# K and V of the earlier tokens, two chunks at a time, by seven half-size products

## The edit

Two chunks of tokens, a and b, are taken as one pair. With x as a 2 x 2 block matrix of half the features each (its rows a and b) and the weights of K and V as another, the four results K_a, V_a, K_b and V_b come from seven products of half depth (Strassen's form with fewer sums) in place of eight. Because the sums mix tokens, each token is multiplied by its own norm ahead of the sums: the norms are spread over the partitions by a matmul with ones, and VectorE scales x with them. VectorE makes four sums of x per pair, GpSimd once four sums of the weights. ScalarE keeps three partial sums out of PSUM, VectorE adds three of the results. One pair stays as before (its chunks are projected plainly); eleven go by seven products. W_down's eight pieces are loaded twice, once only to be summed, and once to be coded in the own stage. Buffers are laid out anew, so that the block of the core's own tokens takes the place of staged pieces, and the split of W_p comes after G.

```diff
+def quarters(q):
+    a, b = chunks_of(q)
+    return [("pk", a), ("pv", b), ("pv", a), ("pk", b)]
+PRODUCTS = ("P1", "P2", "P6", "P7", "P5", "P3", "P4")
+SUMS = {0: [0, 1, 16], 1: [2, 3, 4], 2: [5, 6, 7], 3: [17], 4: [8, 9], 5: [10, 11], 6: [14, 15], 7: [12, 13], 8: [18, 19],
+        9: [20, 21], 10: [22], 11: [23]}
+CODES = {3: [0, 1], 4: [2, 3], 5: [4, 5], 6: [6, 7], 8: [12, 13], 9: [10, 11], 10: [14, 15], 11: [8, 9]}
+LATE_CODES = list(range(2 * PER_MAT, PIECES))
...
 TensorE
+        def multiply(q, dst, block, other, start=True):
+            for k in range(2):
+                mm = passes(dst[:], lambda a: x_parts(q)[:, a, block, k * P:(k + 1) * P], lambda b: other(b, k), start and k == 0, k == 1)
+            mm.then_inc(product_done, 1)
+        def spread_norms(q):
...
+            pe.matmul(norm_bank(q)[:, 0:2 * P], ones_r[:], norms_diagonal[:].rearrange("p c t -> p (c t)"), start=True, stop=True,
+                      skip_group_check=True).then_inc(norms_spread, 1)
+        def pair(q):
+            last_a, last_b = chunks_of(q - 1)
+            pe.wait_ge(xlo_ready, x_split(q) - 1)
+            pe.wait_ge(x_scaled, q)
+            multiply(q, bank_y(q), A11, k_rows(0))
...
+                pe.wait_ge(quarter_added, added(q - 1, K_A))
+            multiply(q, bank_x, A12, k_rows(2))
+            if q + 1 < PAIRS:
+                spread_norms(q + 1)
+            add_to_state(last_a)
+            pe.wait_ge(xlo_ready, x_split(q))
+            pe.wait_ge(snapshot_taken, snapshot(q, "P1"))
+            pe.wait_ge(tlo_ready, 2)
+            multiply(q, bank_y(q), S2, of_t(T2), start=False)
...
+                pe.wait_ge(quarter_added, added(q - 1, K_B))
+            multiply(q, bank_z, S3, of_t(T3))
+            add_to_state(last_b, range(1))
+            pe.wait_ge(snapshot_taken, snapshot(q, "P6"))
+            multiply(q, bank_y(q), S1, of_t(T1), start=False)
+            add_to_state(last_b, range(1, KT))
+            pe.wait_ge(snapshot_taken, snapshot(q, "P5"))
+            multiply(q, bank_y(q), S4, v_rows(2), start=False)
+            pe.wait_ge(quarter_added, added(q, V_B))
...
+            multiply(q, bank_z, A22, of_t(T4), start=False)
-        for c in range(FIRST, PREFIX):
-            pe.wait_ge(xlo_ready, c - FIRST + 1)
-            project("pk", K_, c)
-            project("pv", V_, c)
-            for _ in range(2 if FIRST < c < FIRST + 4 else 1):
-                add_to_state(added)
-                added += 1
...
+        for q in range(1, PAIRS):
+            pair(q)
...
         own_transposed("k", w_kv[:, K_], 0)
+        add_to_state(PREFIX - 2)
+        own_transposed("k", w_kv[:, K_], 1)
         add_to_state(PREFIX - 1)
...
 ScalarE
             if n < WQ:
-                act.wait_ge(bank_full, len(EARLY))
+                act.wait_ge(piece_coded, len(CODE_ORDER) - len(LATE_CODES))
                 dst = x_own[:, 0, ks, :]
...
+        for q in range(1, PAIRS):
+            if q > 1:
+                silu_of(q - 1, K_B)
+            keep(q, "P1", of_p1_p5)
+            if q > 1:
+                high_of(q - 1, K_B)
+            silu_of(q, K_A)
+            high_of(q, K_A)
+            if q + 1 < PAIRS:
+                split_x(q + 1)
+            keep(q, "P6", of_p6)
+            if q + 1 < PAIRS:
+                split_combined(q + 1)
+            if q + 2 < PAIRS:
+                square_x(q + 2)
+            if q == PAIRS - 1:
+                for t in SUMS[q]:
+                    sum_piece(t)
+            keep(q, "P5", of_p1_p5)
+            if q < PAIRS - 1:
+                sum_piece(SUMS[q][0])
+            silu_of(q, V_B)
+            high_of(q, V_B)
...
+            silu_of(q, V_A)
+            high_of(q, V_A)
+            if q == PAIRS - 1:
+                for n in range(2):
+                    split_late(XO + n)
+        silu_of(PAIRS - 1, K_B)
+        high_of(PAIRS - 1, K_B)
...
-        function_of(("q", 0))
-        for n in range(2):
-            split_late(WP + n)
-        for m in range(1, KT):
+        for m in range(KT):
             function_of(("q", m))
         for m in range(KT):
             function_of(("g", m))
+        for n in range(2):
+            split_late(WP + n)
...
 VectorE
+        def scale_x(q):
...
+            norms = norm_bank(q)[:, 0:2 * P].rearrange("p (c t) -> p c t", c=2).unsqueeze(2).broadcast_to((P, 2, KT, P))
+            dve.tensor_tensor(raw, raw, norms, ALU.mult).then_inc(x_scaled, 1)
+        def combine_x(q):
...
+            dve.tensor_tensor(s1, a22, a21, ALU.add).then_inc(combined, 1)
+            dve.tensor_tensor(s3, a11, a21, ALU.subtract).then_inc(combined, 1)
+            dve.wait_ge(combined, 4 * q - 3)
+            dve.tensor_tensor(s2, s1, a11, ALU.subtract).then_inc(combined, 1)
+            dve.wait_ge(combined, 4 * q - 1)
+            dve.tensor_tensor(s4, a12, s2, ALU.subtract).then_inc(combined, 1)
...
+        for q in range(1, PAIRS):
+            if q > 1:
+                add_up(q - 1, K_B)
+                low_part(quarters(q - 1)[V_A])
+                low_part(quarters(q - 1)[K_B])
+            add_up(q, K_A)
+            if q + 1 < PAIRS:
+                scale_x(q + 1)
+                combine_x(q + 1)
+            low_part(quarters(q)[K_A])
+            if q + 1 < PAIRS:
+                low_x(q + 1)
...
+            for t in CODES.get(q, [])[:1]:
+                code_piece(t)
+            add_up(q, V_B)
+            if q + 1 < PAIRS:
+                low_combined(q + 1)
+            for t in CODES.get(q, [])[1:]:
+                code_piece(t)
+            low_part(quarters(q)[V_B])
...
-        ffn_scales()
+        for n in range(2):
+            low_late(XO + n)
...
+            for t in range(TT):
+                dve.tensor_scalar(diagonals[:, t, :], ident[:], rms_own[:, t:t + 1], None, ALU.mult).then_inc(diagonal_ready, 1)
+        add_up(PAIRS - 1, K_B)
+        low_part(quarters(PAIRS - 1)[V_A])
+        low_part(quarters(PAIRS - 1)[K_B])
...
 GpSimd
         rms_of(0, FIRST, 1)
+        combine_weights()
+        rms_of(FIRST, FIRST + 2, 2)
+        for q in range(1, PAIRS):
+            norms_of(q)
```

More of the change, by code:

```diff
@@ L50 @@
 LN_EPS = 1e-5
+NORM_FLOOR = 1e-30
 QUANT_EPS = 1e-8
@@ L71, with product, quarter, added @@
 ORDER_COLUMNS = {use: n + 1 for n, use in enumerate(BY_COLUMNS)}
+OWN_RING = [("n", 0)] + OWNED
+ORDER_OWN = {use: n for n, use in enumerate(OWN_RING)}
+PRODUCTS = ("P1", "P2", "P6", "P7", "P5", "P3", "P4")
+A11, A12, A22, S1, S2, S3, S4 = range(7)
+T1, T2, T3, T4 = range(4)
+K_A, V_B, V_A, K_B = range(4)
+def product(q, name):
+    return len(PRODUCTS) * (q - 1) + PRODUCTS.index(name) + 1
+def quarter(q, which):
+    return 4 * (q - 1) + which + 1
+def added(q, which):
+    return 3 * (q - 1) + (K_A, V_B, K_B).index(which) + 1
+def snapshot(q, name):
+    return 3 * (q - 1) + ("P1", "P6", "P5").index(name) + 1
+def x_split(q):
+    return 1 + 2 * q
 def scaled(use):
@@ L82, in parts_of_chunk, with summed, coded, first_load @@
     return max(ORDER_SPLIT[kind, c] for kind in kinds)
[L85 to L108, removed]
+STREAM = RESIDENT + SPARE
+CODED_FROM = [STREAM + 1, STREAM + 2]
+LOADS = ([(t, t) for t in range(8)] + [(16, STREAM)]
+         + [(8, 0), (9, 1), (10, 2), (11, 3), (14, 0), (15, 1), (12, 4), (13, 5), (8, 4), (9, 5)]
+         + [(t, STREAM) for t in range(2 * PER_MAT + 1, PIECES)]
+         + [(t, STREAM + 1 + t % 2) for t in range(2 * PER_MAT, PIECES)])
+SUMS = {0: [0, 1, 16], 1: [2, 3, 4], 2: [5, 6, 7], 3: [17], 4: [8, 9], 5: [10, 11], 6: [14, 15], 7: [12, 13], 8: [18, 19],
+        9: [20, 21], 10: [22], 11: [23]}
+CODES = {3: [0, 1], 4: [2, 3], 5: [4, 5], 6: [6, 7], 8: [12, 13], 9: [10, 11], 10: [14, 15], 11: [8, 9]}
+LATE_CODES = list(range(2 * PER_MAT, PIECES))
+SUM_ORDER = [t for q in range(PAIRS) for t in SUMS[q]]
+CODE_ORDER = [t for q in CODES for t in CODES[q]] + LATE_CODES
+SUMMED_IN = {0: 2, 1: 7, 2: 11}
+CODED_FROM = {0: 3, 1: 8}
+def summed(t):
+    return SUM_ORDER.index(t) + 1
+def coded(t):
+    return CODE_ORDER.index(t) + 1
+def first_load(t):
+    return min(n for n, load in enumerate(LOADS) if load[0] == t)
+def last_load(t):
+    return max(n for n, load in enumerate(LOADS) if load[0] == t)
+def earlier_in_slot(n):
+    return [i for i in range(n) if LOADS[i][1] == LOADS[n][1]]
+def freed_in(n):
+    t = LOADS[n][0]
+    uses = SUMS if last_load(t) != n else CODES
+    return min((q for q in uses if t in uses[q]), default=PAIRS)
+def loads_at(q):
+    return [n for n in range(len(LOADS)) if earlier_in_slot(n) and freed_in(earlier_in_slot(n)[-1]) == q]
+def build(nc, x_first, x_rows, x_pairs, x_own_t, x_own_rows, w_vk, w_late, w_ffn, out):
     ctx = ExitStack()
@@ L174, in build, with x_parts, combined_raw, slot_of_piece @@
     t32 = sb("t32", [P, T_SLOTS, D], F32)
[L175 to L179, removed]
+    of_p1_p5 = sb("of_p1_p5", [P, D], F32)
+    of_p6 = sb("of_p6", [P, D], F32)
     below = sb("below", [P, PIECE], F16)
```

(226 more changed lines are left out.)

301 lines of the change are left out of this document (201 added, 100 removed).

## What the kernel has to compute

```
xn = x * rsqrt(mean(x*x) + eps)               # x: 4096 tokens x 512
q, k, v = silu(xn Wq'), silu(xn Wk'), silu(xn Wv');  g = sigmoid(xn Wg')
o = causal linear attention of q, k, v        # state: 512 x 512, sum of k' v
x = layernorm(x + (o * g) Wp')
wu, wg, wd = ternary(W_up), ternary(W_gate), ternary(W_down)
   # ternary(w): s = mean|w| + 1e-8;  clip(round(w / s), -1, 1) * s
out = layernorm(x + (silu(x wu') * (x wg')) wd')
```

## The kernel as it stood

| what | before |
|---|---|
| median of 3 runs | 411.0 us (409.5 to 411.29) |
| profiled execution, its own time | 409.37 us |
| span of its slowest core | 407.6 us |
| TensorE busy | 400.8 us, 98% of the span |
| ScalarE busy | 200.2 us, 49% |
| VectorE busy | 192.5 us, 47% |
| GpSimd busy | 37.8 us, 9% |
| mean granted TensorE clock, slowest core | 1.0 |
| DMA | 35.98 MB, 88 GB/s |

### Profiler output for the unedited kernel

The page is one execution under the profiler, slowest core; times in us unless marked ns, Lnnn a source line. Parts: engine busy times, 40 slices in busy tenths (PEclk is TensorE's granted clock), DMA queues, the critical chain, the costliest instruction groups (busy, mean ns, idle before and its releaser), DMA issues.

```text
span 407.6 us, 5053 instructions; the slowest of 8 cores (406.7 to 407.6 us)
## 1 busy us (share of the span) xinstructions
PE 400.8 (98%) x1946; PEld 309.1 (76%) x1946; DVE 192.5 (47%) x288; ACT 200.2 (49%) x355; POOL 37.8 (9%) x83
## 2 busy tenths in 40 slices
PE   8999999999999999999999999999999999999994
PEld 7888888888888888888888888888888944444453
DVE  3435222266742387633587646364325443224473
ACT  4769565745776537676454336544211542223300
POOL 1020000031000040020220000000002200000021
PEclk9999999999999999999999999999999999999999
DMA  8999731015663045561210032100000000000011
GB/s 192 308 254 324 264 104 51 2 51 186 227 202 111 0 141 173 204 206 59 96 51 2 1 103 60 45 0 2 0 2 0 2 2 0 0 2 0 1 53 51
DMA packets 10968, 35.98 MB, mean 88 GB/s; under 512 B 1216, under 2 KB 1472, under 8 KB 10816
## 3 DMA queue, kind: packets, MB, share of 16 engines
q1 hardware_dynamic: 10944, 35.66, 28.0%
HBM read 34.60 MB, written 1.05 MB: 87 GB/s over the span
## 4 chain that ended last, share of the span: by engine, by line
PE 97%; DMA 1%; ACT 1%; DVE 0%; POOLq 0%; issue 0%; POOL 0%; ACTq 0%
PE work L332 47%; PE state L332 23%; PE state L493 13%; PE work L500 6%; PE work L342 3%; PE state L342 3%; PE state L500 1%; DMA raw_first<-x_first 1%; PE work L466 1%; PE work L435 0%; ACT y L674 0%; ACT w_kv L544 0%; ACT x_early L541 0%; POOLq L960 0%; ACT yT L679 0%
## 5 line engine op out<-in xcount | busy, mean ns | idle before, releaser
L332 PE MATMUL work<-w_kv,x_parts 128*128 128x512 f32 x576 | 134.5, 389 | 0.0
L332 PEld LDWEIGHTS work<-w_kv,x_parts 128*128 128x128 f32 x576 | 108.1, 188 | 22.4
L738 DVE TENSOR_TENSOR kv_parts<-t,kv_parts 128x512 fp32r<-128x512 f32 x56 | 38.7, 691 | 89.4 <-ACT kv_parts L590 89.4
L332 PE MATMUL state<-kv_parts 128*128 128x512 f32 x336 | 80.2, 389 | 0.0
L332 PEld LDWEIGHTS state<-kv_parts 128*128 128x128 f32 x336 | 63.1, 188 | 13.1
L582 ACT ACTIVATE t<-work,rms 128x512 f32<-128x512 f32 x52 | 35.7, 687 | 72.4 <-PE work L332 65.9
L493 PE MATMUL state<-yT,codes 128*128 128x512 f16 (+1 forms) x352 | 57.4, 321 | 0.0
L493 PEld LDWEIGHTS state<-yT,codes 128*128 128x128 fp8e4 x352 | 29.2, 98 | 26.3
L590 ACT ACTIVATE kv_parts<-t 128x512 fp32r<-128x512 f32 x56 | 35.4, 633 | 4.5 <-PE state L332 2.8
L765 DVE SCALAR_TENSOR_TENSOR codes<-stage,thr,below 128x1024 fp8e4<-128x1024 f32 x24 | 30.8, 1284 | 0.9
L882 DVE SCALAR_TENSOR_TENSOR h<-silu_u,ffn_scale,state 128x512 f32<-128x512 f32 x16 | 12.0, 747 | 29.5 <-PE state L493 27.5
(11 more groups left out here) (106 smaller groups left out, 375.0 us busy)
## 6 DMA issues: line engine op xcount, KB each, us to landing
x_raw<-x_chunks SPq DMA_DIRECT2D x24, 512.0 KB, 6.4
stage<-w_ffn SPq DMA_DIRECT2D x24, 512.0 KB, 5.3
late<-w_late SPq DMA_DIRECT2D x6, 512.0 KB, 3.6
raw_vk<-w_vk SPq DMA_DIRECT2D x8, 256.0 KB, 6.9
raw_first<-x_first SPq DMA_DIRECT2D x4, 256.0 KB, 6.5
x_raw<-x_first_rows SPq DMA_DIRECT2D x2, 512.0 KB, 10.2
late<-x_own_t SPq DMA_DIRECT2D x2, 512.0 KB, 15.4
rows_own<-x_own_rows SPq DMA_DIRECT2D x1, 1024.0 KB, 18.3
```

The source lines that it names most:

```text
L332: mm = pe.matmul(dst, lhs(a), rhs(b), start=start and n == 0, stop=stop and n == 2, skip_group_check=True)
L738: dve.tensor_tensor(parts_of(use, 1), slot32(use)[:, 0:cols], parts_of(use, 0).bitcast(F32), ALU.subtract).then_inc(lo_ready, 1)
```

## Expected

TensorE was taken to bound the kernel where the change acts, with VectorE nearly filling the shorter period. 411 - 13.5 (products) + 3 (loop) + 4 (own-stage boundary) + 2 (opening and W_p) gave about 406 us, range 399 to 413.

## Timing with the edit

Slower: a run takes 4.0% more time than it did.

The changed kernel is slower: 426.2 and 426.9 us in the two executions that are compared, a ratio of 1.0405 to the kernel before (95% interval 1.0376 to 1.0435; before, 409.4 to 411.3 us over the same runs). In a part of the executions, of both kernels and of the experiments, two or more cores ran at a lower granted clock (0.81 for 100 us and more in the traces that hold it) and are left out everywhere: "cores at full clock" are those with a mean granted clock over 0.95, from all executions of a kernel.

A forecast was written before the change was run, and what follows sets the result against it.

The forecast's parts named there:

- the path through the pairs and the stage edges: Whole kernel: eleven pairs lose about 13.5 us; 3 us returned for the loop, 4 and 2 us added for stalls.
- VectorE's loop: Pairs that code two pieces: 14.0 us of operations plus a wait for ScalarE, near 16 us; about 3 us given back.
- The products' saving: TensorE in the pairs: 16.3 us falls to about 15.1 us each, about 13.5 us less for eleven pairs.
- The boundary to the own stage: Before the own K: two copies, two low parts of x_own and the diagonals stand in the way, about 4 us.
- The opening and the scores: GpSimd's weight sums before the first norms and ScalarE's later split of W_p: together 2 us.
- the later split of W_p: ScalarE splits W_p just ahead of the state's copies; part of 2 us shared with GpSimd's weight sums.
- The strongest way to the other side: Coding pairs: VectorE-ScalarE handovers add 0.8 us to the 16 us loop, pairs take 16.8, time near 416 us; slower overall 0.23.

## Looking back

### Why the prediction was wrong

The main cause of the 4% is that TensorE, which never waited in these stages before, now stands still at five places, 19.9 us on the slowest core (core 5), and that its granted clock halves behind the stops, which costs some 10 us more (the same matmuls just behind the stops against those at full clock: 2.6 us in the opening, 1.8 in the fifth pair of chunks, 2.5 in the ninth, 1.6 at the boundary to the own stage, 1.6 at the scores). Against that stand 13.3 us that the products save (eleven pairs at 15.11 us in place of 16.32): 16.6 us more by this sum, and 17.5 by the spans, 425.1 against 407.6. With the blocks of token rows asked for one pair earlier, two loads of W_down that only serve its sum left out, and the split of the core's own tokens moved into the last pair, the kernel went from a ratio of 1.0405 to 0.9952 of the time before: these places, three of the five, carry the sign of the result.

The step that failed is the path through the pairs and the stage edges. The prediction let only VectorE's loop lengthen the pairs; the loads, and ScalarE standing in front of them, it put at nothing without a reason, and no stop was charged with the slower clock behind it.

- The products' saving, predicted at 13.5 us, was right: each undisturbed pair took 15.10 to 15.11 us, as summed.
- VectorE's loop was the wrong limit. The prediction put it at near 16 us in the pairs that code two pieces (14.0 us of operations and a wait for three of ScalarE's) and gave back 3 us for it. Such pairs took 15.1 us, with TensorE never waiting, once the loads came in time. The loop takes about 14.4 us (13.1 and 1.3): operations follow each other closer than their mean times (128x512: 0.60 us against 0.69), so that the 18 of a pair took 13.1 us, and the wait was 1.3 us in place of 1.9.
- What did stop the pairs was not in the prediction: the loads. The queue that issues them works in order, so a block of rows whose place was free at 95.6 us was asked for only after the pieces ahead of it (issued at 120.3 us, landed 9.2 us later). A piece of W_down that was only to be summed went through a single place and stood in the same queue, so that ScalarE waited 6.2 us for it, in front of the work that TensorE needed. With the rows asked for one pair earlier and two of these loads left out, all waits in the pairs were gone on the slowest core, and the median of the cores at full clock took 411.7 us in place of 420.4: 8.7 us.
- The boundary to the own stage was seen, but too small: 4 us predicted, 6.8 us of waiting measured, and 1.6 us of half clock behind it (0.9 on the eight matmuls with the diagonals, 2.07 against 1.16 us, and 0.7 on the first twelve of K, 3.73 against 3.00). The term left out ScalarE's four squares and two operations on V, which stood ahead of the two copies (232.4 to 236.9 us). With the split moved into the last pair the kernel took 417.4 us, the median core 8.6 us less.
- The opening and the scores were given 2 us together. The opening alone waited 3.6 us on the slowest core: GpSimd's four sums and four copies of the weights took 17.2 us (23.3 to 40.5) ahead of the norms. With the copies on ScalarE that wait went; what it is worth to the whole was not separated, since the waits in the pairs changed too.
- The scores' wait, 2.1 us, was put down to the later split of W_p. That split does stand ahead of the state's copies (2.0 us on ScalarE). But with it put back, beside the other edits, the wait was again 2.1 us: the coding of W_down on VectorE, which the prediction didn't count there, then delayed G's last scaling by 5.8 us in place of 2.6. How the two share the wait stays open.
- The half clock was not priced at all. With matmuls that compute nothing used put in three of the waits, the granted clock of core 5 was 1.00 in place of 0.79 over the opening and the boundary, and twelve matmuls after the boundary took 3.00 us in place of 3.73.

The strongest way to the other side was named with the wrong engine: it was to be the handovers between VectorE and ScalarE, at 416 us. The stops at the stage edges and the order of the loads were enough.

With all five places worked on, the median core took 401.1 us, 6.1 under the kernel before, and not 13.3: a wait of 2.1 us at the scores and 1.0 us at the boundary stay, VectorE codes in the own stage, and on some cores TensorE still waits up to 1.3 us in the first pair that goes by seven products. How much of the rest each of them is, was not tried.

### What to carry to other kernels

Where one engine runs without a gap, a change that takes work from it is priced by what it makes that engine wait for at each edge of a stage, and each wait is priced with the slower clock behind it. List, for every in-order engine and for the queue that issues the loads, what stands ahead of the item that the bound engine needs next: a load behind a load that waits for a place is late even if its own place is free. And when a chain is summed, take the spacing of operations from a timeline, not their mean time.

### What the runs showed that was not expected

Beside GpSimd's sums and copies of the weights, VectorE's subtractions of two 128x512 operands in SBUF took 2.02 us each in place of 0.69, eight in 16.17 us; in the pairs from 140 us on, they took 0.687. The mean hides two steps (shortest, median and longest in ns of the ten from 24.9 to 44.7 us):

```profile
L1063 DVE TENSOR_TENSOR kv_parts<-t,kv_parts x10: 732/1523/2893, 24.9 to 44.7; 128x512 fp32r<-128x512 f32 x10
```

Beside a sum (2.74 to 2.99 us on GpSimd) most took 2.89 us, beside the copies (1.43 us each) 1.52. With the copies moved to ScalarE, VectorE's low parts were back at 0.68 to 0.69 us as soon as the last sum had ended (core 2, to 38.8 us). The Trainium skill, page "SBUF — State Buffer", section "SBUF: two separate sides", says that GpSimd and VectorE share a pair of ports that one of them holds for a whole instruction, also when VectorE has two operands in SBUF; these rows agree with it, one VectorE operation to one of GpSimd, but no run here took the sums away. A sum of 128x1024 took GpSimd 2.74 to 2.99 us there, where VectorE takes 1.21 for as many columns.

The granted clock fell to its lower level, 1.2 of 2.4 GHz, just behind the waits (0.50 from 44 to 48 us on core 5) and stayed at 1.00 when matmuls filled the same waits. The Trainium skill, page "TensorE: Matmul & The Clock Gate", section "Part 1: The HAM clock gate (the "warmup" mystery)", says that a monitor of TensorE's activity gates the clock between these two levels; the filled waits agree. The loss did not follow from the length of a wait alone: after an opening wait of 3.0 us on core 2 the first two spreads of norms were 11.13 us apart, after 3.6 us on core 5 it was 13.54 us.
